# Order of decays and evictions on ScalarE in five units of a selective-scan kernel

## What was changed

In units 4, 9, 10, 11 and 12 ScalarE issues the decay at the start of the unit, ahead of that unit's evictions (Z, F, T or M). In the other units the decay keeps its place behind them.

```diff
                 for j in range(UNITS):
 
+
+                    if j in (4, 9, 10, 11, 12):
+                        decay_of(j + DECAYS)
                     if j == 1 and s.ahead:
...
                     if j == 13 and s.front:
                         gates(f, "M", 0, (2,))
 
-                    decay_of(j + DECAYS)
+                    if j not in (4, 9, 10, 11, 12):
+                        decay_of(j + DECAYS)
```

## What the kernel has to compute

```python
xz = einsum('bld,de->ble', layernorm(h), W_in)     # 384 channels x, 384 channels z
xp, z = silu(xz[..., :384]), xz[..., 384:]
x_dbl = xp @ W_x                                   # 48 rows for dt, 16 for B, 16 for C
dt = softplus(x_dbl[..., :48] @ W_dt + b_dt)
# over the tokens t, for 384 channels x 16 states:
s = exp(dt_t * A) * s + (dt_t * xp_t) * B_t        # the decay is exp(dt_t * A)
y_t = sum over states of s * C_t
h = h + layernorm(((y + D_skip * xp) * silu(z)) @ W_out) * gamma + beta
h = h + gelu(layernorm(h) @ W0 + b0) @ W1 + b1
```

## The kernel as it stood

| what | value |
|---|---|
| median of 3 runs | 4470.2 us (4469.96 to 4474.91) |
| profiled execution, time | 4467.65 us |
| profiled execution, span | 4465.9 us |
| TensorE matmul busy | 3663.0 us (82%) |
| VectorE busy | 3843.5 us (86%) |
| ScalarE busy | 3359.9 us (75%) |
| GpSimd busy | 3744.8 us (84%) |
| mean granted TensorE clock | 0.835 |
| idle of VectorE ahead of its scans (L995) | 426.2 us, of which 396.3 behind ScalarE's decay (L636) |

### Its profile

How to read it: one execution, slowest core, us unless ns; L and a number is a source line. 1 busy time by engine, 2 the same in 40 slices (tenths; PEclk the granted TensorE clock), 3 DMA queues, 4 the chain that set the end, 5 groups by cost and what they waited for, 6 DMA issues and landing times.

```text
span 4465.9 us, 63744 instructions
## 1 busy us (share of the span) xinstructions
PE 3663.0 (82%) x16165; PEld 2106.4 (47%) x16165; DVE 3843.5 (86%) x3768; ACT 3359.9 (75%) x6023; POOL 3744.8 (84%) x2786
## 2 busy tenths in 40 slices
PE   3688888888888888888888888888888888888876
PEld 2344544544444444444544444444545444444544
DVE  6689889889888888889889888889889888888886
ACT  1677777777777777777777787777777777777774
POOL 2788888888888888888888888888888888888884
PEclk9688888888888888888888888888888888888887
DMA  2332332332332332333332323323323323323320
GB/s 61 125 102 98 124 101 98 124 102 97 124 102 97 124 101 97 124 98 101 124 100 99 124 96 103 124 95 104 124 94 105 124 94 105 124 88 110 118 85 26
DMA packets 187983, 464.56 MB, mean 104 GB/s; under 512 B 23701, under 2 KB 97236, under 8 KB 187952
## 3 DMA queue, kind: packets, MB, share of 16 engines
q1 hardware_dynamic: 182352, 463.54, 31.5%
q0 software_dynamic: 5600, 0.67, 0.1%
HBM read 388.14 MB, written 82.18 MB: 105 GB/s over the span
## 4 chain that ended last, share of the span: by engine, by line
PE 41%; ACT 20%; DVE 18%; issue 15%; POOL 3%; DMA 3%; DVEq 0%; ACTq 0%; SPq 0%; POOLq 0%
PE work L802 18%; DVE states L995 11%; PE y_ps L789 9%; ACT states L636 9%; PE y_ps L824 3%; DVE big L1005 3%; PE work L809 2%; PE work L816 2%; PE y_ps L788 2%; POOL big L539 2%; PE work L859 2%; ACT xn L643 2%; ACT L740 2%; DVE stats L985 1%; DVE res L1028 1%
## 5 line engine op out<-in xcount | busy, mean ns | idle before, releaser
L995 DVE TENSOR_TENSOR_SCAN states<-states,big 128x972 f32<-128x972 f32 x1024 | 2235.9, 2183 | 426.2 <-ACT states L636 396.3
L539 POOL TENSOR_TENSOR big<-big,bcr 128x972 f32<-128x972 f32 x1024 | 2295.6, 2259 | 304.1 <-DMA big<-u_blocks 262.2
L636 ACT ACTIVATE states<-big,A 128x324 f32<-128x324 f32 x3072 | 1462.8, 523 | 298.3 <-DVE big L1005 296.0
L789 PE MATMUL y_ps<-big,fold 128*32 128x324 f32 x6144 | 999.6, 507 | 322.3 <-DVE big L1005 322.3
L1005 DVE TENSOR_TENSOR big<-states,bcr 128x972 f32<-128x972 f32 x1024 | 1192.7, 1165 | 80.4
L802 PE MATMUL work<-xT,w_in 96*128 96x324 f32 x1536 | 663.8, 584 | 190.9 <-ACT xz L652 189.8
L802 PEld LDWEIGHTS work<-xT,w_in 96*128 96x128 f32 x1536 | 355.1, 246 | 500.7 <-ACT xz L652 226.1
L789 PEld LDWEIGHTS y_ps<-big,fold 128*32 128x32 f32 x6144 | 190.1, 114 | 840.8 <-DVE big L1005 469.5
L802 PE MATMUL work<-x2T,w 96*128 96x324 f32 x1536 | 491.3, 464 | 0.6 <-ACT x2T L671 0.6
L802 PEld LDWEIGHTS work<-x2T,w 96*128 96x128 f32 x1536 | 290.9, 200 | 223.2 <-issue 130.4
L658 ACT ACTIVATE gT<-work,b 128x324 f32<-128x324 f32 x384 | 203.6, 530 | 252.2 <-PE work L802 245.4
(11 more groups left out here) (129 smaller groups left out, 4487.0 us busy)
## 6 DMA issues: line engine op xcount, KB each, us to landing
big<-dt_blocks SPq DMA_DIRECT2D x256, 486.0 KB, 5.3
big<-u_blocks SPq DMA_DIRECT2D x256, 486.0 KB, 4.9
bcr<-bc_rows SPq DMA_DIRECT2D x128, 648.0 KB, 5.0
img<-img_dram SPq DMA_DIRECT2D x64, 588.0 KB, 3.7
u_blocks<-u SPq DMA_DIRECT2D x192, 162.0 KB
dt_blocks<-dt SPq DMA_DIRECT2D x192, 161.5 KB
out_dram<-obuf SPq DMA_DIRECT2D x64, 147.0 KB
out_dram<-obuf SPq DMA_DIRECT2D x64, 96.0 KB
```

The source lines that it names most:

```text
L539: nc.gpsimd.tensor_tensor(rows3(dBx[:, r, :]), rows3(u_rep[:, chunk, :]), bcr[:, b.par, 0, q, None, :].broadcast_to([P, ROWS, NTOK]), ALU. ...
L636: last = nc.scalar.activation(states[:, buf, t], dt_rep[:, chunk, t], ACT.Exp, scale=A[:, e, q:q + 1])
L789: last = nc.tensor.matmul(y[BLOCK * i:BLOCK * i + BLOCK, :], fold[:], prod[:, j % PRODS, r * NTOK:(r + 1) * NTOK], start=False, stop=(q == ...
L995: nc.vector.tensor_tensor_scan(states[:, buf, 0:UNIT], states[:, buf, 0:UNIT], dBx[:, j % DRIVES, :], 0.0, ALU.mult, ALU.add).then_inc(sca ...
```

## A guess before measuring

The prediction took a ring of ScalarE evictions, TensorE projections and VectorE scans as the bound. Unit 12's decay cancelled against the one leaving; unit 4 left 62 x 1.0 = 62 us, giving 4408 us (4370 to 4446).

## Measured

| | before | after |
|---|---|---|
| median of 4 runs | 4472.56 us | 4335.64 us |
| profiled execution, time | 4467.65 us | 4338.85 us |
| profiled execution, span | 4465.9 us | 4337.1 us |
| VectorE busy, share of the span | 3843.5 us (86%) | 3844.1 us (89%) |
| mean granted TensorE clock | 0.835 | 0.852 |

The account below looks back on a forecast made before the run.

Parts of the forecast that it names:

- These cancel: Around the gelu: the 1.43 us decay leaving ahead of it equals the one entering before the M eviction; no net change.
- the period moves only with that eviction: Units 12 to 0: first M eviction, then TensorE's M2 and down projection, then VectorE's 0.30 us wait set the batch period.
- The term for unit 4: Scan 6 starts 0.77 us earlier, decay 9 about 1.0; everything after follows by about 1.0 us, 62 us in all.
- The way to slower: If TensorE paces the hidden evictions, the 1.43 us decay ahead of M is added: 89 us, 4559 us; slower 0.11.

## Afterwards

### Why the prediction was wrong

The forecast was 4408 us (4370 to 4446), 62 us less than before; the kernel took 4335.6 us, 137 us less. The direction was right, the size half of it.

**The main cause** of the gain is the decay issued in unit 11 (decay 13; a unit issues the decay of the scan two units on). Before, it ran for 1.43 us on ScalarE between the last hidden eviction (F, of the feed-forward's first projection) and the gelu, in the gap between these two rows of the kernel before:

```profile
2065.51 0.53 ACT L658 ACTIVATE gT<-work,b 128x324 f32<-128x324 f32 x1 [0.56 <-PE work L802]
...
2067.39 1.28 ACT L736 ACT_TABLE_LOAD   x1
```

Now it runs ahead of the last two hidden evictions, and the gelu starts 1.31 us behind the end of the last hidden eviction, not 2.64. Everything behind the gelu follows. With the decay of unit 11 alone put ahead, the kernel took 4384.9 us, 88 us less; with those of units 4 and 11, 4353.8 us, 119 us less.

**The step that failed:** "These cancel." The prediction set the decay that leaves the stretch ahead of the gelu against the decay of unit 12 that enters it behind the gelu, since both lie ahead of the first M eviction. For that eviction they do cancel: from the end of the last hidden eviction to it, 5.78 us before and 5.83 us after. But it took the end of the batch to hang on that eviction through TensorE alone ("the period moves only with that eviction"). There are two paths to the last output sum, VectorE's `obuf<-work`, which closes the batch. One goes from the M eviction through TensorE's third M projection and down projection; the other goes through decay 14, which stood behind the M evictions, then scans 14, 15 and the next batch's scan 0 on VectorE. Before the change VectorE's path, 11.43 us from the M eviction, was the longer one in two batches of three; TensorE's took 11.8 us in the third, where its clock was low. These are the two kinds of batch in the kernel before, from M to the output sum (us, PE busy, PEld, DVE, ACT, POOL, granted clock, DMA share, GB/s):

```profile
2004.72:2016.53 11.81, 11.32 (x49) 9.53 (x52) 9.17 (x6) 9.99 (x17) 8.16 (x4) 0.71 0.78 261
2071.82:2083.24 11.42, 10.93 (x59) 8.64 (x59) 9.08 (x6) 9.61 (x16) 8.40 (x4) 0.85 0.77 256
```

And after the change, where decay 14 is ahead of the M evictions and TensorE's path remains:

```profile
2015.17:2025.44 10.27, 9.80 (x49) 8.26 (x52) 9.27 (x6) 8.65 (x15) 7.39 (x4) 0.83 0.81 277
```

So the move of unit 12 costs the M eviction 1.38 us and shortens what follows by about as much (11.55 to 10.28 us), and the move of unit 11 is clear gain: 1.22 us a batch from the last hidden eviction to the output sum, 62 x 1.22 = 76 us, where the prediction had none. The test of it: with the decay of unit 12 left behind and the other four moved, the kernel took 4337.6 us, no different from the whole change, though the M eviction came 1.38 us sooner. That the move of unit 12 pays for itself depends on TensorE's clock, which was 0.83 to 0.84 in all of 56 batches of the whole change. With units 11 and 12 alone moved, half of the batches ran at 0.71 and needed 11.6 us in place of 10.4, and the kernel took 4438.5 us, some 54 us more than with unit 11 alone.

**How this could have been read.** The prediction took the 0.30 us for which the output sum waited for TensorE in one batch as the rule, and set it beside the M eviction of the next batch, whose output sum did not wait for TensorE. That wait occurs in 22 of 64 batches. The Trainium skill, page "PSUM — Partial Sum Buffer", section "Engine vs sequencer instructions", says that ScalarE's queue is "strict FIFO"; the traces agree, as the M eviction moved from 3.14 to 4.52 us behind the start of the gelu by one decay put ahead of it. By the same order, decay 14 behind the M evictions already belonged to a path of its own.

**The term for unit 4** (62 us) was too large for that unit by itself: moved alone it gave 38 us (4431.9 us). Its start was right: scan 6, which waited 1.08 us on the mean, no longer waits, and the exponentials behind the Z evictions came 1.50 us sooner. That everything behind would follow by about 1.0 us did not hold for this unit alone: 0.39 us reached the first hidden eviction, and other waits appeared or grew, for TensorE's patch projection and at scan 11, whose mean wait grew from 1.68 to 2.09 us. In the whole change, the stretch from the output sum to the first hidden eviction is shorter by 0.80 us a batch, 62 x 0.80 = 50 us.

**The way to slower** was priced at 89 us for a late M eviction. With unit 12 alone moved the kernel took 4541.6 us, 72 us more: the price is real, and it isn't paid in the whole change because the gelu comes earlier there by as much. Why 12 alone costs so much more than VectorE's shorter path gives back is TensorE's clock, below.

**What stays open.** Units 9 and 10 weren't moved by themselves. Without them, with units 4 and 11 moved, the kernel was 18 us above the whole change, with runs that spread over 21 us, so that what they add is bounded rather than measured. The trace shows where it would lie: from the first to the end of the last hidden eviction 9.24 us without them, 8.70 with the whole change. VectorE's scan 12, which waited for ScalarE's decay before, waits 0.75 us on the mean for GpSimd's drive after; whether GpSimd limits further gains wasn't tried.

### What to carry to other kernels

Where an engine works in program order through a mixture of work for two consumers, write down both paths to the place where they meet and price them separately; "one comes in, one goes out" cancels only on the path that holds both. Before taking the engine that ended last in one repetition as the bound, count in how many repetitions it did: a wait of 0.3 us in a third of them says that two paths are nearly even. A short instruction just ahead of a long serial piece (here 1.43 us ahead of a gelu with its two table loads) is a good candidate to move first.

### What the runs showed of the hardware

TensorE's clock went with the idle time ahead of the third M projection, but not with that time alone. The granted clock is that of the stretch from the M eviction to the output sum, counted over 56 batches of each kernel:

| idle ahead, us | units whose decay is moved ahead | granted clock (batches) |
|---|---|---|
| 1.78 | 4, 9, 10, 11 | 1.00 (52), 0.85 to 0.86 (4) |
| 2.12 to 2.19 | 11 | 1.00 (14), 0.85 to 0.86 (42) |
| 2.05 to 2.19 | 4, 11 | 1.00 (30), 0.85 to 0.86 (26) |
| 3.11 | 4 | 0.85 (56) |
| 3.11 to 3.12 | none (before) | 0.85 (36), 0.71 (20) |
| 3.14 | 4, 9, 10, 11, 12 (after) | 0.83 to 0.84 (56) |
| 3.48 and 3.54 to 3.55 in turn | 11, 12 | 0.71 to 0.72 (28, at 3.48), 0.84 (28, at 3.54 to 3.55) |
| 4.47 | 12 | 0.71 (56) |

As a mean over the stretch, 0.71 is a longer part of it at the half level, 1.2 GHz, than 0.84. The same projections and sums took 10.3 us at 0.83 and 11.7 us at 0.71, 1.4 us a batch, which is as much as the decay in dispute. The Trainium skill, page "TensorE: Matmul & The Clock Gate", section "What's actually happening", says that the throttled state is the default and that activity releases it. The runs agree at the two ends, 4.47 us of idle with the longer time at the low level in every batch and 1.78 us with none in 52 of 56; in between the order breaks, as 3.48 us went with a lower clock than 3.55. What decides between two batches of nearly the same pause was not tried.
